# A two-layer gated, routed and attending network on one core: other orders for every engine, squares of the normalisations on other engines, a changed loop end

## What was changed

It has eight parts.

- **Squares.** Four of the sixteen squares leave GpSimd from the third normalisation on: (2,0), (2,1), (2,3) and (3,2) go to ScalarE, (3,3) to VectorE. Of the first two normalisations ScalarE takes (0,0), (0,3) and (1,0). ScalarE reads the centred values out of PSUM, ahead of VectorE's copy, which then waits for the square.
- **First normalisation.** VectorE does two of the four absolute values (`absolutes`, two instructions each) and ScalarE two.
- **Search.** ScalarE's second and third count come ahead of the sigmoids of the relative thresholds. The last `center_input` comes behind the spread of the quantile, in place of one warming product.
- **Second normalisation.** VectorE's copy of quarter 0 comes behind the last product of the gate; the variances are issued with less between them.
- **Third normalisation and attention.** All orders are new: queries of quarter 0 come after two variances, two query maxima ahead of the last two scalings, ScalarE's query copies ahead of its last two Ln and Exp, and so on down to the last attending product.
- **Fourth normalisation.** The last variance has a bank of its own (7 in place of 3), and no longer waits for the third's Ln.
- **Front of the last loop.** The small products for the router's weights alternate with blocks of the loop; two warming products are gone; scaling starts when the first experts' weights are there.
- **Last loop.** UPS_AHEAD is 3. Of a finished quarter VectorE adds one bank to X; ScalarE copies the other bank to SBUF (`f_half_out`, into HALF) and GpSimd adds it. The next down waits for VectorE's addition and ScalarE's copy only. In the last quarter VectorE does both (`f_add_last`). The middle of the last step has banks of its own and is issued a step sooner.

The core of the diff, in the order of the file:

```diff
-UPS_AHEAD = 5
+UPS_AHEAD = 3
...
+        HALF = REL[:, N:]
...
-            return 3 if n == 3 else 2 + q % 2
+            return (3, 3, 3, 7)[q] if n == 3 else 2 + q % 2
...
+            if n == 2 and q == 1:
+                pe.wait_ge(y_taken, NQ)
             if 4 * n + q >= 2:
-                pe.wait_ge(ln_taken, 4 * n + q - (n < 3))
+                pe.wait_ge(ln_taken, 4 * n + q - (n < 3 or q == 3))
...
+        def ln_act_square(act, n, q):
+            act.wait_ge(xc_ready, 4 * n + q + 1)
+            if 4 * n + q:
+                act.wait_ge(sq_ready, 4 * n + q)
+            if n:
+                act.wait_ge(t_ready, 4 * n)
+            x, of = centered(n, q)
+            act.activation(of(SQ), x, ACT.Square).then_inc(sq_ready, 1)
...
+            if (n, q) in ACT_SQUARES:
+                dve.wait_ge(sq_ready, 4 * n + q + 1)
...
+        def ln_dve_square(dve, n, q):
+            dve.wait_ge(xc_copied, 4 * n + q + 1)
+            dve.wait_ge(sq_ready, 4 * n + q)
+            dve.tensor_tensor(SQ[:, cols(q)], XC[:, cols(q)], XC[:, cols(q)], ALU.mult).then_inc(sq_ready, 1)
...
+        ACT_SQUARES = ((0, 0), (0, 3), (1, 0), (2, 0), (2, 1), (2, 3), (3, 2))
...
+            return PS[:, Z1_BANK[t % 2]] if t // 2 == STEPS - 1 else tile_of(t, Z2_BANK)
...
-            center_input(3)
...
-            keep_clock(pe, WT, 0, 1)
+            center_input(3)
...
-            keep_clock(pe, WT, 0, 3)
+            keep_clock(pe, WT, 0, 2)
...
+            center_gated(0)
+            center_gated(1)
+            center_gated(2)
+            ln_pe_var(pe, 1, 0)
+            center_gated(3)
+            ln_pe_var(pe, 1, 1)
+            ln_pe_var(pe, 1, 2)
+            ln_pe_var(pe, 1, 3)
...
+                elif s < STEPS - 1:
                     pe.wait_ge(hw_ready, 2 * s - 1)
...
-                if p == 0 and u:
-                    pe.wait_ge(x4_ready, 2 * u)
+                if s == 0:
+                    pe.wait_ge(fw_dve, 1)
+                    pe.wait_ge(fw_act, 3)
+                elif p == 0:
+                    pe.wait_ge(x4_ready, 2 * u - 1)
+                    pe.wait_ge(fw_act, 3 + u)
...
-            keep_clock(pe, WT, 3, 2)
...
+            ln_pe_var(pe, 2, 0)
+            ln_pe_center_crossed(pe, 2)
+            ln_pe_var(pe, 2, 1)
+            ln_pe_center_crossed(pe, 3)
+            queries(0)
+            ln_pe_var(pe, 2, 2)
+            ln_pe_var(pe, 2, 3)
+            keys(0)
+            keys(1)
+            queries(1)
+            values(0)
+            keys(2)
+            keys(3)
+            values(1)
+            queries(2)
+            values_turn()
+            keys_turn(0)
+            keys_turn(1)
+            queries_back(0)
+            contexts()
+            queries_back(1)
+            heads()
+            queries(3)
+            queries_back(2)
+            mixes(0)
+            mixes(1)
+            queries_back(3)
+            queries_back(4)
+            attend(0)
+            middle_scale_spread()
+            queries_back(5)
+            center3(0)
+            attend(1)
+            queries_back(6)
+            attend(2)
+            queries_back(7)
+            router_bias()
+            center3(1)
+            ln_pe_var(pe, 3, 0)
+            attend(3)
+            center3(2)
+            ln_pe_var(pe, 3, 1)
+            center3(3)
+            ln_pe_var(pe, 3, 2)
+            ln_pe_var(pe, 3, 3)
+            f_route(0)
+            f_up(0)
+            f_route(1)
+            f_route(2)
+            f_route(3)
+            f_up(1)
+            f_logits_turn()
             f_mid(0)
-            pe.wait_ge(t3_out, 1)
+            f_up(2)
+            f_weights_turn()
+            f_parts_turn()
+            f_bias_spread()
             f_weights_spread(0)
             f_weights_spread(1)
...
+            f_mid(1)
+            f_down(0)
+            f_mid(2)
             f_up(4)
-            for s in range(STEPS):
+            f_down(1)
+            for s in range(2, STEPS):
                 if s + UPS_AHEAD < STEPS:
                     f_up(s + UPS_AHEAD)
-                if s + 1 < STEPS:
-                    if s == 0:
-                        pe.wait_ge(fb_out, 1)
+                if s < STEPS - 2:
                     f_mid(s + 1)
-                if s == 0:
-                    pe.wait_ge(fw_dve, 2)
-                    pe.wait_ge(fw_act, 2)
+                if s == STEPS - 3:
+                    f_mid(STEPS - 1)
                 f_down(s)
...
+            ln_act_square(act, 0, 0)
+            ln_act_rstd(act, 0, 0, 0)
+            ln_act_rstd(act, 0, 1, 0)
+            ln_act_square(act, 0, 3)
+            ln_act_rstd(act, 0, 2, 0)
+            ln_act_rstd(act, 0, 3, 0)
+            for q in (2, 3):
+                act.wait_ge(abs_ready, q)
+                act.wait_ge(t_ready, q + 1)
+                act.activation(AB[:, cols(q)], T[:, cols(q)], ACT.Abs, scale=SCALE).then_inc(abs_ready, 1)
...
-            relative_threshold(0)
             full_below(1)
             channel_hidden(0)
+            relative_threshold(0)
             channel_weights(0)
+            full_below(2)
...
+            ln_act_square(act, 1, 0)
...
+            def f_half_out(u):
+                act.wait_ge(wo_done, PAIRS * (u + 1))
+                act.activation(HALF[:, cols(u)], PS[:, Y2_BANK[1]], ACT.Copy).then_inc(fw_act, 1)
+
+            ln_act_square(act, 2, 0)
+            ln_act_square(act, 2, 1)
+            ln_act_log(act, 2, 0, 0)
+            ln_act_exp(act, 2, 0)
+            ln_act_log(act, 2, 1, 0)
+            ln_act_square(act, 2, 3)
+            ln_act_exp(act, 2, 1)
+            queries_out(0)
+            queries_out(1)
+            ln_act_log(act, 2, 2, 0)
+            ln_act_exp(act, 2, 2)
+            ln_act_log(act, 2, 3, 0)
+            ln_act_exp(act, 2, 3)
+            queries_exp(0)
+            keys_exp(0)
+            queries_exp(1)
+            values_copy()
+            queries_out(2)
+            keys_exp(1)
+            queries_out(3)
+            keys_out(0)
+            values_out()
+            keys_out(1)
+            queries_exp(2)
+            queries_out(4)
+            contexts_out()
+            queries_out(5)
+            queries_exp(3)
+            queries_store(0)
+            queries_store(1)
+            queries_out(6)
+            queries_exp(4)
+            queries_exp(5)
+            mixes_out(0)
+            queries_store(2)
+            mixes_out(1)
+            queries_out(7)
+            queries_exp(6)
+            queries_store(3)
+            queries_store(4)
+            queries_store(5)
+            queries_exp(7)
+            queries_store(6)
+            queries_store(7)
+            ln_act_log(act, 3, 0, 1)
+            ln_act_exp(act, 3, 0)
+            ln_act_square(act, 3, 2)
+            ln_act_log(act, 3, 1, 1)
+            ln_act_exp(act, 3, 1)
+            ln_act_log(act, 3, 2, 1)
+            ln_act_exp(act, 3, 2)
+            ln_act_log(act, 3, 3, 1)
+            ln_act_exp(act, 3, 3)
             f_h1(0, 0)
-            ln_act_rstd(act, 3, 3, 1)
             f_h1(0, 1)
-            f_h1(1)
-            act.wait_ge(fl_chain, 4)
-            act.activation(f_logits[:, :, :], f_logits[:, :, :], ACT.Exp).then_inc(fe_ready, 1)
-            f_h1(2)
-            for g in (1, 3):
-                act.wait_ge(fb_ready, (2, 5)[g // 2])
-                act.activation(FW[:, 2 * g:2 * g + 2], PS[:, Y2_BANK[1]].rearrange("p (g n) -> p g n", g=2), ACT.Copy).then_inc(fw_act, 1)
-                if g == 1:
-                    act.wait_ge(fb_ready, 3)
-                    act.activation(FB[:, :], PS[:, Z2_BANK[2], 0:N], ACT.Copy).then_inc(fb_out, 1)
-            for s in range(3, STEPS):
+            f_h1(1, 0)
+            f_exp()
+            f_h1(1, 1)
+            f_h1(2, 0)
+            f_bias_out()
+            f_weights_out(1)
+            f_h1(2, 1)
+            f_weights_out(2)
+            f_weights_out(3)
+            f_h1(3, 0)
+            f_h1(3, 1)
+            f_h1(4, 0)
+            f_h1(4, 1)
+            for s in range(5, STEPS):
+                if s >= 7 and s % PAIRS == 3:
+                    f_half_out(s // PAIRS - 1)
...
+            def absolutes(q):
+                dve.wait_ge(t_ready, q + 1)
+                start(dve.tensor_scalar(QT[:, cols(q)], T[:, cols(q)], SCALE, None, ALU.mult))
+                start.wait()
+                dve.scalar_tensor_tensor(AB[:, cols(q)], QT[:, cols(q)], -1.0, QT[:, cols(q)], ALU.mult, ALU.max).then_inc(abs_ready, 1)
+
+            ln_dve_copy(dve, 0, 0)
+            ln_dve_copy(dve, 0, 1)
+            ln_dve_copy(dve, 0, 2)
+            ln_dve_scale(dve, 0, 0)
+            absolutes(0)
+            ln_dve_scale(dve, 0, 1)
+            absolutes(1)
+            ln_dve_copy(dve, 0, 3)
+            ln_dve_scale(dve, 0, 2)
+            ln_dve_scale(dve, 0, 3)
...
-                if q == NQ:
-                    ln_dve_copy(dve, 1, 0)
...
+            ln_dve_copy(dve, 2, 0)
```

(55 more changed lines are left out.)

## The program it belongs to

```python
n = ln(x)                                     # layer 0, gate
th = sigmoid(tp2 @ relu(tp1 @ n)) * quantile(abs(n), 0.85, per image)
x = x + n * sigmoid(10 * (abs(n) - th)) * channel_gate(n) * sigmoid(conv3x3(n))
t = ln(x)                                     # layer 0, mixture of 8 experts
w = top-2 of softmax(t @ router), renormalised
x = x + t + sum_e w[e] * (gelu(t @ w1[e] + b1[e]) @ w2[e] + b2[e])
n = ln(x)                                     # layer 1, attention with 8 heads of 16
q, k, v = softmax(Wq n + bq, 16 dims), softmax(Wk n + bk, positions), Wv n + bv
x = x + Wo @ (q . (k v^T)) + bo
t = ln(x)                                     # layer 1, 8 experts, all used
w = softmax(mean(t, images) @ Wr + br)
for e in range(8):
    h = relu(bn2(relu(bn1(t @ W1[e])) @ W2[e]))
    y += w[:, e] * (h @ Wo[e] + bo[e])
x = x + t + y
```

## The kernel as it stood

| | us |
|---|---|
| device time of three runs | 208.19, 209.35, 209.94; median 209.35 |
| the profiled execution | 209.46 |
| its span (first to last instruction) | 207.5 |
| TensorE busy | 181.6 (87%) |
| VectorE busy | 141.2 (68%) |
| ScalarE busy | 110.7 (53%) |
| GpSimd busy | 75.5 (36%) |
| mean granted clock of TensorE | 0.932 of full speed |

### Profiler output for the unedited kernel

How to read it: one execution, slowest core, us unless ns; L and a number is a source line. 1 busy time by engine, 2 the same in 40 slices (tenths; PEclk the granted TensorE clock), 3 DMA queues, 4 the chain that set the end, 5 groups by cost and what they waited for, 6 DMA issues and landing times.

```text
span 207.5 us, 3486 instructions
## 1 busy us (share of the span) xinstructions
PE 181.6 (87%) x1265; PEld 76.4 (37%) x1265; DVE 141.2 (68%) x311; ACT 110.7 (53%) x183; POOL 75.5 (36%) x105
## 2 busy tenths in 40 slices
PE   6986679869999899999999889799889999999880
PEld 4324632234254222222245568352233454332220
DVE  2468888769658848888976885856356257574852
ACT  2198848404787966453027676736675555555000
POOL 8480097620870130414553297673304500000000
PEclk9999655587999999999999996999999999999999
DMA  5629338000000000000000000000000000202022
GB/s 163 173 54 134 52 108 329 0 0 3 0 0 5 0 3 0 0 0 3 0 0 5 0 0 3 0 0 3 2 0 0 3 0 5 49 0 52 0 54 51
DMA packets 5761, 6.50 MB, mean 31 GB/s; under 512 B 2008, under 2 KB 5368, under 8 KB 5616
## 3 DMA queue, kind: packets, MB, share of 16 engines
q1 hardware_dynamic: 5024, 5.62, 10.5%
q10 hardware_dynamic: 720, 0.66, 1.4%
HBM read 4.01 MB, written 1.05 MB: 24 GB/s over the span
## 4 chain that ended last, share of the span: by engine, by line
PE 58%; DVE 20%; ACT 8%; issue 6%; POOL 4%; DMA 2%; DVEq 0%; SPq 0%; ACTq 0%
PE ps L722 7%; PE ps L382 6%; PE ps L893 5%; PE ps L673 5%; PE ps L940 5%; PE ps L927 5%; PE ps L589 3%; PE ps L367 3%; PE ps L570 2%; ACT hidden_of_all_tokens L392 2%; DVE hidden_of_all_tokens L1296 2%; ACT hidden_of_all_tokens L1103 2%; PE ps L853 2%; PE ps L692 2%; DMA x_resid<-in_x 2%
## 5 line engine op out<-in xcount | busy, mean ns | idle before, releaser
L1705 DVE SCALAR_TENSOR_TENSOR gated_x<-ps,bn_shift_negated,hidden_of_all_tokens 128x512 f32<-128x512 f32 x32 | 22.5, 745 | 16.2 <-PE ps L930 16.0
L1201 ACT ACTIVATE hidden_of_all_tokens<-ps,bn_shift,bn_scale 128x512 f32<-128x512 f32 x32 | 23.1, 773 | 14.0 <-PE ps L893 14.0
L1103 ACT ACTIVATE hidden_of_all_tokens<-ps,weights 128x512 f32<-128x512 f32 x32 | 19.9, 685 | 9.1 <-PE ps L673 8.9
L1557 DVE TENSOR_TENSOR hidden_of_all_tokens<-hidden_of_all_tokens,ps 128x512 f32<-128x512 f32 x32 | 20.5, 682 | 5.8 <-PE ps L692 5.7
L386 POOL TENSOR_TENSOR hidden_of_all_tokens<-hidden_of_all_tokens 128x512 f32<-128x512 f32 x16 | 18.1, 1149 | 15.9 <-DVE hidden_of_all_tokens L404 12.1
L392 ACT ACTIVATE hidden_of_all_tokens<-ps,weights 128x512 f32<-128x512 f32 x16 | 10.9, 683 | 23.8 <-PE ps L382 23.1
L411 DVE TENSOR_TENSOR x_normed<-hidden_of_all_tokens 128x512 f32<-128x512 f32 x16 | 12.5, 782 | 12.6 <-ACT hidden_of_all_tokens L394 12.4
L893 PE MATMUL ps<-x_normed,weights 64*64 64x512 f32 x128 | 20.8, 598 | 0.3 <-ACT hidden_of_all_tokens L1201 0.2
L382 PE MATMUL ps<-hidden_of_all_tokens,weights 128*128 128x512 f32 x32 | 16.9, 624 | 2.3 <-POOL hidden_of_all_tokens L386 1.3
L940 PE MATMUL ps<-gated_x,weights 64*64 64x512 f32 x32 | 16.5, 595 | 2.0 <-DVE x_resid L1713 1.4
L673 PE MATMUL ps<-x_normed,weights 64*64 64x512 f32 x128 | 17.4, 612 | 1.0 <-ACT hidden_of_all_tokens L1103 1.0
(11 more groups left out here) (289 smaller groups left out, 383.9 us busy)
## 6 DMA issues: line engine op xcount, KB each, us to landing
weights<-in_weights SPq DMA_DIRECT2D x1, 2087.5 KB, 8.1
out_x<-x_resid SPq DMA_DIRECT2D x8, 128.0 KB, 2.4
hidden_of_all_tokens<-hidden_of_all_tokens SPq DMA_DIRECT2D x7, 128.0 KB, 3.7
x_resid<-in_x ACTq DMA_DIRECT2D x4, 128.0 KB, 3.5
x_resid<-in_x SPq DMA_DIRECT2D x4, 128.0 KB, 3.7
weights<-in_weights SPq DMA_DIRECT2D x1, 419.0 KB, 6.1
taps_shifted<-taps_padded SPq DMA_DIRECT2D x9, 18.1 KB
weights<-in_weights SPq DMA_DIRECT2D x1, 130.0 KB, 2.3
```

The costliest lines, as they stand in the source:

```text
L1103: act.activation(HID[:, cols(t)], tile_of(t, Z_BANK), ACT.Gelu, bias=w("b1", cols=slice(p, p + 1))).then_inc(gelu_done, 1)
L1201: act.activation(h1_tile(t), tile_of(t, Z1_BANK), ACT.Relu, bias=bn_c[:, p:p + 1], scale=bn_a[:, p:p + 1]).then_inc(h1_ready, 1)
L1557: dve.tensor_tensor(HID[:, cols(t)], HID[:, cols(t)], cb, ALU.mult).then_inc(hs_ready, 1)
L1705: dve.scalar_tensor_tensor(HW[:, t % PAIRS].rearrange("p (b n) -> p b n", n=N), tile_of(t, Z2_BANK).rearrange("p (b n) -> p b n", n=N), ne ...
```

## Timing with the edit

Run time went down by 4.3%.

The changed kernel takes 200.88 us (median of four runs, 198.84 to 203.10) against 209.64 for the kernel before (four runs, 208.19 to 211.73); the ratio is 0.957 with a 95% interval of 0.946 to 0.969. Run again beside the last three experiments it took 200.41 (ratio 0.959, 0.954 to 0.963). Some executions of any of these kernels are slower by a per cent or more: medians here are over all runs, ratios over the fast ones alone against fast runs of the kernel before beside them, and one of e8's twelve runs took 332.88 us, for a reason that no trace shows. The prediction was 200.7, between 197.5 and 205.8. The parts of the sum did not all come out as written, and some of the errors cancel.

A forecast was written before the change was run, and what follows sets the result against it. TensorE bounds the expert loops; between them no engine is full and the order of handing over work is the limit. 0.1 + 0.8 + 0.3 + 2.0 + 2.5 + 3.1 = 8.8, so 209.46 - 8.8 = 200.7 us, range 197.5 to 205.8.

The forecast's parts named there:

- Expert loop moves bodily: First mixture of experts, 62.1 to 104.6 us: left alone by the change, it shifts with whatever comes before it.
- First normalisation, +0.1: 0 to 17 us: squares without a copy first, fewer absolutes on ScalarE; 0.1 us gained, bounds -0.6 to +0.6.
- Search, +0.8: 17 to 47 us: counts ahead of sigmoids, second sum 1.15 sooner; 0.8 us gained, bounds 0.4 to 1.1.
- Second normalisation, +0.3: 47 to 62 us: second routing product 1.15 sooner by replay, 0.8 from the search; 0.3 gained, bounds -1.0 to +0.8.
- Third to fourth, +2.0: 104.6 to 151.3 us: earlier queries, squares off GpSimd; replay 2.9 sooner, 2.0 taken after collisions, bounds 0 to 3.5.
- collisions: Third to fourth normalisation: GpSimd and VectorE instructions slowing each other when side by side; two such cases, 1.1 us.
- Rival (c): Attention: new order leaves TensorE idle longer, 13 us of work run at the lower clock; 213.7 us, chance 0.06.
- Rival (a): 104.6 to 165 us: engines' alternation stays the bound, only dropped warming (1.1) gained there; 204.1 us, chance 0.16.
- Front of the last loop, +2.5: 151.3 to 165 us: blocks between small products, earlier scaling, 2.2 us of waits left; 2.5 gained, bounds 0.5 to 3.0.
- Loop and tail, +3.1: 165 to 202.6 us: of 4.2 us of stalls 1.1 are left; 3.1 gained, bounds 2.0 to 3.5.
- Rival (b): Normalisations: ScalarE becomes the bound, the third loses 3 us and the last loop's front wins nothing; 208.2 us, chance 0.08.
- the rule that was weighed: Trainium skill: simple arithmetic belongs on VectorE; at its word ScalarE squares add 4.4 us to the third normalisation, 205.1 us.

The follow-up runs named there:

- the last three experiments: The changed kernel with a keys scaling swapped ahead of a query maximum (200.40 us), with the router's bias product moved earlier (198.98), and with both (199.70).
- e8: The kernel before, with two warming products in each of TensorE's two waits ahead of the attention's 64 small products: 208.22 us, ratio 0.994.
- e4: The kernel before with only the five squares of the third and fourth normalisation moved, four to ScalarE and one to VectorE: 212.64 us, ratio 1.013.
- e2: The changed kernel with the old orders up to the end of the first expert loop: 203.69 us, ratio to before 0.965.
- e5: The changed kernel with VectorE doing both additions of every finished quarter, the next down product waiting for both: 201.47 us, ratio to before 0.964.
- e6: The changed kernel with the last loop's old end: ups five steps ahead, last middle product in the shared banks and old place: 202.68 us, ratio to before 0.969.
- e3: The changed kernel with all eight squares of the third and fourth normalisation on GpSimd, orders staying new: 202.64 us, ratio to before 0.967.
- e9: The changed kernel with VectorE's second scaling of the keys swapped ahead of the third query maximum: 200.40 us, ratio to before 0.962.
- e1: The kernel before with the new orders and squares of the first normalisation, search and second normalisation only: 207.56 us, ratio 0.989.

## Afterwards

### Why the prediction was right, step by step

- **Expert loop moves bodily:** right, 42.50 us both times.
- **First normalisation, +0.1:** open. The input's arrival scatters by 1.6 us.
- **Search, +0.8:** the step that failed is that the sigmoids behind the third count take a part of the lead back (1.1 down to 0.8). From the first sum to the spread it is 13.98 in place of 15.74, 1.76: the second sum 1.26 sooner (1.15 said), the third another 0.23, and the last 0.27 with a clock that rose. At the same clock (second profile of after, 14.27) the gain is 1.47: the product that the spread stands behind starts 1.46 sooner where 0.8 was said, as much as the third sum, so the sigmoids took nothing. 0.36 is lost again up to the quantile (4.73 against 4.37); 0.2 of that is the small products there, which had the full clock before and the lower one in two other profiles of the old search (e8 4.57, e4 4.58).
- **Second normalisation, +0.3:** nothing in sum; from the quantile to the second routing product 15.19 before, 15.27 after. The step that failed is a replay without the new wait of GpSimd's squares: with that wait and the old order it is 15.74 (e2) and 15.75 (e4), so the orders gained 0.5 and the wait cost as much. Together with the search 1.3 against 1.1.
- **Third to fourth, +2.0:** 3.6 measured; 2.1 with the clock taken out (88.83 of e8 to 86.74). The first subtraction came 3.3 sooner (3.9 said). The first attending product came 0.9 sooner (0.6 said), but only by the clock: the replay took the 3.56 us of the small products over as a duration, and against e8, where they took 2.08, the product comes 0.6 later (68.92 behind the second routing product against 129.66 - 61.35 = 68.31). So the step that failed is the lead there: none of it is left, and 2.7 are gained behind it, up to the last scaled quarter (17.82 against 20.52; the replay had 2.3, less 1.1 for collisions, and the prediction takes 2.9 - 1.1 as 2.0). That 2.0 and 2.1 agree is luck. Rival (c) looked at the rows of the clock and had the sign the wrong way round.
- **Rival (a)**, that the alternation stays the bound: at the same clock nothing is won up to the first attending product, as it says, but what follows is shorter by those 2.7 and by the front of the last loop.
- **Front of the last loop, +2.5:** 1.6. With 39 blocks left the loop stood at 164.24 before and at 156.85 after: 12.95 against 11.37 behind the last scaled quarter. The waits left were 0.9 more than counted.
- **Loop and tail, +3.1:** 3.1 (38.37 against 35.24 to the last product). Additions 1.2 (1.6 said) by e5, the end 1.4 (1.6 said) by e6; 0.5 is left without an experiment.
- **Rival (b)**, ScalarE's squares too dear, is wrong here, but e4 shows how it would have come about. The row decided rightly against the rule that was weighed: 592 ns for a square, and with the squares back on GpSimd B is 1.45 longer (e3).

The sum is 9.6 in the three stretches where 8.7 was said, the medians give 8.8 and 8.6. The missing 0.8 to 1.0 lies ahead of the first sum or in the clock, which differs from run to run; it was not settled. That the median fits to 0.2 us is partly luck: +1.6 in the attention, -0.9 at the front of the loop, and this.

### What to carry to other kernels

When several engines alternate and none is full, ask of each moved instruction whose queue head will wait for it: the same five squares are worth 1.45 us in one order and cost 0.5 in another. A duration taken from a stretch at the lower clock is not a property of the instruction; replay it at both levels, and look for the stretch in a second execution before its clock is put down to the order. Where TensorE is full, a small product that is due much later belongs into an earlier hole (1.2 us here for moving one of 1.05).

### What the runs showed of the hardware

A VectorE scaling of 128x256 f32 in SBUF took 1.18 us beside a GpSimd subtraction that had begun 0.03 earlier, and ended 0.15 behind it. Where it began within the last 0.25 us of a GpSimd operation it took 0.40 and again ended 0.15 behind it, and with GpSimd idle it took 0.35 (e9, and 117.67 in before). By the Trainium skill (SBUF — State Buffer, SBUF: two separate sides) a VectorE operation in a two-port mode and a GpSimd operation want the same pair of ports, and whichever starts first holds it for its whole instruction. The rows agree; in which mode the scaling ran no trace shows.

TensorE's clock differs between executions of the same attention order. Behind waits of 0.74 (e4: 0.73) and 0.64 us the 64 small products took 3.56 and 3.60 us at the lower level in two profiles (before, e4) and 2.08 at the full level in a third (e1). With two warming products in each of these waits they took 2.08 in the one profile taken (e8).
